# Pairing the logits products of the first attention in every second step

### What does this kernel compute?

```python
L1 = einsum('bhnd,bhmd->bhnm', l2norm(q1), l2norm(k1)) * cos_scale
L2 = einsum('bhnd,bhmd->bhnm', l2norm(q2), l2norm(k2)) * cos_scale
G = tanh(delta_gain * (L1 - L2))
A1, A2 = softmax(L1 + G), softmax(L2 - G)
y = einsum('bhnm,bhmd->bhnd', A1 - lambda_full * A2, v)
y = y * rsqrt(mean(y * y) + eps) * subln_weight * (1 - LAMBDA_INIT)
x = x + y @ Wo.T + bo
x = x + ffn(layernorm(x))
...
```

### What does the change do?

Sums move to the front of a step. The logits products of steps s + 2 and s + 3 are both made at the end of odd steps, behind the background; the background gets 2.6 credits in even steps and 0.6 in odd ones, capped at 3.2, where it was 1.6 in each, capped at 2.6. Both output banks are emptied in step k = 0 of the next unit. In k = 1 the first value products of the new unit follow behind the background; before, k = 1 had none and k = 2 had those of two steps.

```diff
     for s in range(-3, NS + NKS):
         step_tanh(s + 2)
         step_exp(s)
+        step_S(s + 1)
         u, k = (s - NKS) // NKS, s % NKS
-        if u < 0 or k == 0 or k >= 3:
-            step_Y(s - 1)
-        elif k == 2:
-            step_Y(s - 2)
+        late_Y = u >= 0 and k == 1
+        if not late_Y:
             step_Y(s - 1)
         step_D(s + 3)
-        step_L(s + 2)
         step_A(s + 1)
-        if u >= 0 and k == 1:
+        if u >= 0 and k == 0:
+            y_out(u, 0)
             y_out(u, 1)
-        step_S(s + 1)
         if s >= 0:
-            bg.step(1.6, 2.6)
+            bg.step(0.6 if s % 2 else 2.6, 3.2)
+        if late_Y:
+            step_Y(s - 1)
+        if s % 2:
+            step_L(s + 2)
+            step_L(s + 3)
         if u >= 0:
-            if k == 0:
-                y_out(u, 0)
             if k == 4:
                 y_rms(u)
             if k == 6:
```

### Where does the old version spend its time?

One profiled execution on the slowest core, in us unless ns is written; L12 is line 12 of the kernel. 1 busy time (PEld: TensorE's weight loads), 2 busy tenths in 40 slices (PEclk: granted clock), 3 DMA queues, 4 the chain that ended last, 5 costly groups with the idle time before them and its releaser, 6 DMA issues.

```text
span 1719.9 us, 40425 instructions; the slowest of 8 cores (1713.2 to 1719.9 us)
## 1 busy us (share of the span) xinstructions
PE 1526.3 (89%) x13344; PEld 785.4 (46%) x13344; DVE 1047.8 (61%) x1939; ACT 1268.2 (74%) x1904; POOL 534.0 (31%) x1090
## 2 busy tenths in 40 slices
PE   2899978899999999999999997759998899989978
PEld 1344434455555555555555554224443344434443
DVE  3474468878788787887878786332625453424214
ACT  2766659899999999999999997103234688878990
POOL 3010015444445444444445445332624000001001
PEclk9999989999999999999999999779998699999999
DMA  9714131211101111110111111944003322221302
GB/s 178 123 52 99 49 75 55 81 32 31 55 20 43 37 33 49 31 53 17 43 42 34 51 19 43 148 74 99 1 1 83 51 72 81 65 73 32 105 11 77
DMA packets 131276, 99.54 MB, mean 58 GB/s; under 512 B 99699, under 2 KB 115187, under 8 KB 131078
## 3 DMA queue, kind: packets, MB, share of 16 engines
q1 hardware_dynamic: 113718, 82.10, 17.7%
q0 software_dynamic: 17360, 14.88, 6.1%
HBM read 67.79 MB, written 20.97 MB: 52 GB/s over the span
## 4 chain that ended last, share of the span: by engine, by line
PE 44%; ACT 23%; issue 12%; DVE 4%; DMA 3%; POOL 1%; ACTq 0%; DVEq 0%; SPq 0%; POOLq 0%
ACT E L175 12%; PE pL L164 10%; ACT Gt L175 7%; PE pY L171 7%; PE pBb L164 6%; PE pB L164 4%; PE pS L166 4%; ACT EB L175 4%; PE pYb L171 4%; PE pL L166 4%; PE pD L164 3%; DVE Sx L184 1%; PE pS L164 1%; DMA xn<-xn 1%; PE pL L171 1%
## 5 line engine op out<-in xcount | busy, mean ns | idle before, releaser
L184 DVE TENSOR_TENSOR Sx<-pL,Gt 128x512 f32<-128x512 f32 x768 | 503.5, 685 | 137.9 <-PE pL L960 54.4
L175 ACT ACTIVATE E<-Sx 128x1024 bf16<-128x1024 f32 (+1 forms) x512 | 433.2, 846 | 15.3 <-DVE Sx L184 14.6
L175 ACT ACTIVATE EB<-pS,cst 128x1024 bf16<-128x1024 f32 (+1 forms) x320 | 295.8, 991 | 66.4 <-PE pS L166 60.9
L175 ACT ACTIVATE Gt<-pD 128x512 bf16<-128x512 f32 x512 | 306.7, 599 | 24.0 <-PE pD L164 15.2
L171 PE MATMUL pY<-V,E 128*128 128x129 bf16 x4096 | 308.0, 221 | 11.3 <-ACT E L175 2.1
L171 PEld LDWEIGHTS pY<-V,E 128*128 128x128 bf16 x4096 | 259.6, 98 | 92.7 <-issue 40.6
L166 PE MATMUL pL<-Q,K 64*128 64x256 bf16 x1536 | 198.6, 274 | 23.6 <-ACT E L175 15.6
L164 PE MATMUL pD<-Qn,K 128*128 128x256 bf16 x1024 | 196.2, 273 | 19.9 <-ACT Gt L175 12.6
L189 POOL TENSOR_SCALAR st<-st 128x1 f32<-128x1 f32 x64 | 17.9, 279 | 505.4 <-DVE st L439 488.8
L175 ACT ACTIVATE E<-pL 128x512 bf16<-128x512 f32 x256 | 154.2, 602 | 6.0 <-PE pL L171 0.9
L166 PE MATMUL pS<-Q,K 64*128 64x512 bf16 (+3 forms) x640 | 120.7, 371 | 24.4 <-ACT EB L175 19.6
(11 more groups left out here) (165 smaller groups left out, 2206.2 us busy)
## 6 DMA issues: line engine op xcount, KB each, us to landing
x<-xN SPq DMA_DIRECT2D x32, 512.0 KB, 5.6
x<-x SPq DMA_DIRECT2D x32, 512.0 KB, 3.2
out<-x SPq DMA_DIRECT2D x16, 512.0 KB, 2.7
x<-fker SPq DMA_DIRECT2D x3, 2048.0 KB
x<-WoT SPq DMA_DIRECT2D x2, 2048.0 KB
xn<-xn SPq DMA_DIRECT2D x16, 256.0 KB, 2.0
w_k<-WkT POOLq DMA_DIRECT2D x2, 1024.0 KB, 44.0
w_v<-WvT POOLq DMA_DIRECT2D x2, 1024.0 KB, 60.2
```

The lines of the kernel that those rows point to most:

```text
L175: q.add(lambda e: e.activation(out, in_, func, **kw))
L184: q.add(lambda e: e.tensor_tensor(out, a, b, op))
```

### What were the times without the change?

| what | before |
|---|---|
| median of 3 runs | 1722.52 us (1720.01 to 1796.77) |
| profiled execution | 1722.18 us, span of its slowest core 1719.9 us |
| TensorE busy | 1526.3 us (89%) |
| ScalarE busy | 1268.2 us (74%) |
| VectorE busy | 1047.8 us (61%) |
| GpSimd busy | 534.0 us (31%) |

### What happened to the run time?

Change in run time: -0.79%.

The kernel with the change takes 1708.15 us (median; 1705.6 us at the lowest). Against the kernel before the ratio is 0.9921 (95% interval 0.9907 to 0.9935): faster by 0.8%, some 14 us, where 42 us were forecast. 1708.15 us lies just above the range's end of 1708. In some executions the cores of a die show a lower granted clock and take longer: such runs are left out of all ratios, and of the first experiment only the time is used.

A forecast was written before the change was run, and what follows sets the result against it. It took ScalarE as the first attention's floor, with TensorE causing the excess: a unit falls from 12.9 to 12.25 us, some 42 us over 64 units, later stages unchanged, giving 1680 us, range 1661 to 1708.

The forecast's parts named there:

- 42 us were forecast: First attention: a unit takes 12.25 us against 12.9, over 64 units some 42 us less.
- the range's end of 1708: Whole kernel: upper end of the predicted range, 1661 to 1708 us around 1680 us.
- the background's mean rate: First attention: background work keeps its mean rate, so the later stages stay.
- TensorE then has slack in every pair: First attention's loop: with about half the logits gaps gone and banks emptied a step earlier, TensorE has slack in every pair.
- ScalarE's floor takes over: First attention's loop: ScalarE sets the pace; two pairs of a unit at 3.0 us, one at 3.05, one at 3.2.
- TensorE's excess: First attention: time above ScalarE's floor comes from TensorE; weight loads at 64-row logits stand still 106.5 us, 0.27 us each.
- one slow pair of steps: First attention: only the pair after the unit's end stays slow, at 3.2 us.
- The forecast's reading of 3.80 us: Kernel before: 3.80 us between exponentials in a pair where a unit ends, against 2.96 us in the best pair.
- Two pairs of a unit were to come to 3.0 us each: First attention: two of a unit's four pairs of steps fall to 3.0 us, part of 12.25 us a unit.
- The feared slowdown: First attention: paired logits hold up TensorE 0.4 us a pair, 33 us more, 1756 us; chance of slower 0.06.

The follow-up runs named there:

- the first experiment: Against the kernel before: logits paired and background uneven, but the unit's end as before; 1730.42 us, ratio 1.0045 (1.0028 to 1.0062).

### Why the gain was a third of the forecast

**The direction was right, and so was the stage.** The first attention fell from 825.9 to 812.7 us, which is all that was gained. The gain lies at the unit's end. On the mean a unit of eight steps takes 0.28 us less. Of this 0.17 us are in the two steps from k = 0, where the old unit's last value products are made, and 0.07 us in the two steps from k = 2. The other four steps give 0.03 us together.

**What brought the gain.** It took all three parts. The time is 1708 us with all of them and 1722 us before; with the unit's end put back it was 1730.4 us, with the background even 1728.2 us, with the logits unpaired 1719.7 us, and with the new unit's end alone 1725.1 us. The two steps from k = 0 got shorter only where the uneven background and the new unit's end came together: 3.20 us with all parts and 3.22 us with the logits unpaired, but 3.37 us before, 3.39 us with the new unit's end alone and 3.40 us with the background even. The uneven background takes matmuls out of step k = 1, which is the longest one: between its delta product (the scaled difference of the logits) and the next, the background's matmuls took 0.30 us on the mean and take 0.08 us now. The pairing keeps the other steps from paying for that. There is one bank for the delta products, and tanh has to empty it in each step, for which ScalarE's program needs 1.45 us a step. In mid-unit two neighbouring distances from one delta product to the next are 1.31 and 1.83 us with the uneven background and no pairing, 1.83 and 1.29 us with pairing and even background, and 1.54 and 1.52 us with both. A long step is lost, and the short one only makes TensorE wait. The prediction put no price on the spread, it only kept the background's mean rate; the spread was worth 20 us.

**The pairing's saving on TensorE was real, and most of it did not arrive.** The paired logits cross between 64-row and 128-row products twice in a pair of steps instead of four times. A crossing costs TensorE 0.10 us: two delta products take 0.22 us, and with logits behind them 0.32 us pass. The Trainium skill (TensorEngine Tiling, Key Properties) says that changing the tiling mode drains TensorE; the traces agree and give the size, which the page does not. Two crossings less are 0.19 us a pair, up to 49 us over 256 pairs; the whole change gained some 14 us. Against that saving stands a new wait: TensorE stands still for 38 us, 2 us before, because the pair's second logits group waits for VectorE's sums, while the logits' wait for exponentials fell from 33 to 14 us.

**The step that failed first: "TensorE then has slack in every pair", and so "ScalarE's floor takes over".** Worked out from the distances in the traces, a pair of steps holds 16 value matmuls at 0.057 us, four delta products and four logits slots (two matmuls run at once) at 0.109 us, the product with the negated identity that takes tanh from one branch at 0.216 us, on the mean 0.52 us of background, and two crossings at 0.096 us: 2.7 us now, and 2.9 us with four crossings. ScalarE's best pair is 2.90 us. So the slack came, but only on the mean: a pair still takes 3.14 us, 3.21 us before. In the single step the work is uneven (1.8 us of TensorE's work behind k = 1), and each engine waits in order for the other and for VectorE, which no later step gives back. The prediction read the weight loads' idle time (0.27 us a group of logits) as TensorE's excess and took its removal for the end of all waits.

**The term that was mis-sized most: the unit's end.** The forecast gave each unit one slow pair of steps, 3.2 us, and put the other three at 3.0, 3.0 and 3.05 us, 12.25 us in all. There are two slow pairs: those from k = 0 and from k = 2 took 3.37 and 3.33 us before and take 3.20 and 3.26 us, 0.21 us more than 3.2 and 3.05, which is 13 us over 64 units. The forecast's reading of 3.80 us was the worst of eight units that repeat at its place, and the pair before it was not read. At this spot the 16 value matmuls in a row became two groups of 8, but both stayed between the same two delta products, and the pair of logits came to stand between them as well: that distance was 2.10 us and is 2.03 us. Moving one group ahead of the first of the two brought it to 1.60 us, but lengthened the distance before it from 1.31 to 1.70 us and left the time at 1706.5 us, since the group then waited for VectorE's copies out of the output banks: in 39 of 45 units it starts 0.15 us behind their end.

**The other terms.** Two pairs of a unit were to come to 3.0 us each; the last two took 3.04 and 3.10 us and take 3.05 and 3.06 us, which makes 7 us over 64 units. The unit before takes 12.85 us, not 12.9; after, 12.57 and not 12.25. And the first 16 of the 64 units, in which the quantization and the preparation run beside them, gained 0.6 us together, where each later 16 gained about 4 us; the forecast took all 64 alike.

**The feared slowdown** was a wait of 0.4 us in each pair, of the paired logits for the exponentials and for VectorE's sums. The wait for the sums came, with 0.15 us a pair on the mean, and the time did not rise. How much of its 38 us reached the time no run shows.

**What holds the rest stays open in part.** Above ScalarE's 2.90 us a pair a unit still loses 1.0 us. Most of that stands in units with background: one unit in eight, with two background matmuls, takes 11.73 us, and the one in which the output projection begins takes 13.41 us; there TensorE also waits in order for a DMA (3.1 us in six units). Yet leaving out six of eight matmuls in the background's larger groups took only 0.23 us from the mean unit, and cutting VectorE's additions and normalization to 16 columns 0.08 us. The two were not cut together. In the first of these TensorE stood idle for 0.83 us before one delta product and was 1.99 us behind with the next. That fits an in-order chain from delta product to tanh to sums and exponentials to value products that holds the rest, but the chain's single waits were not taken away one by one. Why the pairing with the old unit's end is slower than before was only timed, not traced. Moving the sums to the front of a step was not tried alone.

### What carries over to other kernels?

When two in-order engines hand one bank to and fro, sum each engine's work between two hand-overs, step by step, and compare it with the other engine's step: a mean over the loop hides that a long step's loss is not given back by a short one. Before forecasting from a spot in a timeline, take the mean of every spot over a full period of the schedule, here eight units; one unit can be the worst, and the slow spot next to it is easily missed. Price a wait of TensorE by the distance between starts, not by the idle time of a view. Parts of a reordering that balance each other have to be tested together and with one part missing: here the time with one of the three left out lay between 1719.7 and 1730.4 us, and with all three it was 1708 us.

### What was unexpected in the hardware?

A change between 64-row and 128-row products cost 0.10 us each way at a granted clock of 1.00, though the profile's idle time of the weight loads there is 0.27 us. In the traces a load starts up to 0.2 us ahead of its matmul, so its idle time is not the matmuls' loss. Products whose weights have 16 columns cost about the same on the way in and out: the next product starts 0.15 us after one of 128 columns, where 0.056 us pass between two of them. The idle time shown for matmuls errs the other way: a matmul of 256 columns is recorded with 0.28 us while the next starts 0.11 us after it, so the logits' wait for the sums, 13.5 us in 27 places in that view, is 25 us in 66 places by starts in the same window.

ScalarE's exponential of 1,024 columns is recorded with 1.05 us, but the next operation starts 0.95 us after it. The Trainium skill (ScalarE: Activation LUTs, What ACT_TABLE_LOAD costs) gives, for an activation with immediate scale and bias, 186 ns and 0.833 ns for each element, less an overlap of about 93 ns between neighbours. That makes an estimate of 0.95 us, with which the trace agrees.
